# A graph kernel whose one-hot rows are kept in HBM, with the work around three serial turns and one weight product placed elsewhere

## The diff under test

- `hot_d` in HBM holds the one-hot rows of the looked-up chunks. 18 of them are made by ScalarE in the last steps of the first score stage and stored. In the first sum stage these are loaded, and the 15 others are made there and stored; in the second all 33 are loaded, four buffers deep. The third makes all of its 49 as before.
- `BROUGHT` has 16 chunks (19 before), so 33 chunks are looked up (30 before). In the first sum stage `far` is cleared by DMA from a tile of zeros, and no longer by GpSimd.
- In each score stage the last chunk's steps run alone, after all others (`last_alone`). A sigmoid of one column is run ahead of the real one. The second pair of scans in `rowsum_dve` becomes two multiply-adds with run products made once. `h_xc` is signalled earlier by one addition.
- The softmax weights of chunks 32 to 48 are made when the step of chunk 32 (the 33rd) comes, into the bank that held the earlier ones.

```diff
-BROUGHT = [c for c in range(1, T1 // C) if c % 5 in (0, 3)]
+BROUGHT = [c for c in range(1, T1 // C - 2) if c % 3 == 1]
+        hot_d = dram("one_hot_rows", (NC1 - len(BROUGHT), P, C * P), BF16)
+        HOTS = [*OH, *OFF]
+        def last_alone(n, stages, order):
+            for i in range(n - 1):
+                for lag, fn in order:
+                    if i >= lag:
+                        fn(i - lag)
+            done = {fn: n - 1 - lag for lag, fn in stages}
+            for i in range(n - 1, n + max(lag for lag, _ in stages)):
+                for lag, fn in stages:
+                    if lag and done[fn] <= i - lag < n - 1:
+                        fn(i - lag)
+            for lag, fn in sorted(stages, key=lambda stage: stage[0]):
+                fn(n - 1)
...
-        LATER = den[:, 3300:3300 + (T - HELD) * HEADS]
-        WEIGHTS = [(0, HELD, bank[2][:, :]), (HELD, T, bank[3][:, 0:(T - HELD) * HEADS])]
+        WEIGHTS = [(0, HELD, bank[2][:, :]), (HELD, T, bank[2][:, 0:(T - HELD) * HEADS])]
...
             def later_weights(c):
-                for k in ([*range(7)], [*range(7, KC)])[c] if c < 2 else ():
-                    ins = halves_added(pe, 1, k)
-                    if k == KC - 1:
-                        ins.then_inc(signal("sm_back"), 1)
+                if c == HELD // C:
+                    pe.wait_ge(signal("m_z"), c)
+                    for k in range(KC):
+                        ins = halves_added(pe, 1, k)
+                    ins.then_inc(signal("sm_back"), 1)
...
+        EARLY, BATCH = 18, 3
+        LOADED = [EARLY, len(LOOKUPS[1])]
+        def made(c):
+            first = BATCH * (c - FOUND - 4)
+            return range(first, first + BATCH) if 0 <= first < EARLY else ()
+        def hot_store_sp(sp, j):
+            sp.wait_ge(signal("o_hot"), j + 1)
+            sp.dma_start(hot_d[j], HOH[j % BATCH] if j < EARLY else HOTS[j % 4]).then_inc(signal(f"hot_out{j % 2}"), 16)
...
+        def late_hot_act(s_, j):
+            s_.wait_ge(signal(f"o_ids{j % 2}"), 16 * ((j - EARLY) // 2 + 1))
+            s_.activation(HSQ[j % 2], RB[j % 2], ACT.Square, bias=row_of[:, 0:1])
+            s_.drain()
+            s_.wait_ge(signal("o_mm"), j - 3)
+            if j >= EARLY + 4:
+                s_.wait_ge(signal(f"hot_out{j % 2}"), hot_out_need(j % 2, j - 3))
+            s_.activation(HOTS[j % 4], HSQ[j % 2], ACT.Relu, bias=one_c[:, 0:1], scale=-1.0).then_inc(signal("o_hot"), 1)
...
-            cleared = 0
-            for i in range(len(BROUGHT) + 1):
-                if i < len(BROUGHT):
-                    bring_degrees(g, 0, i, top)
-                upto = max(0, BROUGHT[i] - 3) if i < len(BROUGHT) else NC1
-                for c in range(cleared, upto):
-                    g.wait_ge(signal("z_done"), c + 1)
-                    g.memset(far[:, C * c:C * c + C, :], 0.0)
-                cleared = upto
-            g.drain()
+            for i in range(len(BROUGHT)):
+                bring_degrees(g, 0, i, top)
+            g.wait_ge(signal("far_clear"), 16 * NC1)
...
+                def hot_load(j, l=l):
+                    if j >= 4:
+                        sp.wait_ge(signal("o_mm"), LOOKUPS_BEFORE[l] + j - 3)
+                    sp.dma_start(HOTS[j % 4], hot_d[j]).then_inc(signal(f"mask_or_hot{j % 4}"), 16)
...
+                    def clear(c):
+                        sp.wait_ge(signal("z_done"), c + 1)
+                        sp.dma_start(far[:, C * c:C * c + C, :].rearrange("p k f -> p (k f)"), ZERO).then_inc(signal("far_clear"), 16)
+                    staged(NC1, [(0, lambda i: [hot_load(j) for j in due(i) if 4 <= j < (LOADED[l])]), *([] if l else [(0, late_sp)])] + ([] if l else [(4, clear)]) + [(5, store)])
...
-            both(ccol[0:RB1, 0:1], ccol[0:RB1, 1:2])
-            v.tensor_tensor(PF, PF, PB_, ALU.add)
-            v.drain()
-            v.tensor_tensor(PF, PF, MT, ALU.subtract).then_inc(signal("r_total"), 1)
+            v.scalar_tensor_tensor(MR, RUNF, ccol[0:RB1, 0:1], MR, ALU.mult, ALU.add)
+            v.drain()
+            v.scalar_tensor_tensor(PF, RUNB, ccol[0:RB1, 1:2], MR, ALU.mult, ALU.add).then_inc(signal("r_total"), 1)
...
+        def sigmoid_ready(s_):
+            s_.activation(ccol[:, 7:8], one_c[:, :], ACT.Sigmoid)
...
-                staged(NC1, [(0, fill), (1, e2), (2, e3), *dense])
+                steps_ = [(2, e3), (1, e2), *([(0, dense)] if l else []), (0, fill)]
+                hots = [] if l else [(0, lambda i: [hot_make_act(s_, j) for j in made(i)])]
+                last_alone(NC1, [*steps_, *hots], steps_ if l else [*steps_[::-1], *hots])
...
-                staged(NC1, [(0, turn), (1, m1), (2, m2), (3, m3), *([] if l else [(0, seek)])])
+                steps_ = [(3, m3), (2, m2), (1, m1), (0, turn)]
+                if l:
+                    last_alone(NC1, steps_, steps_)
+                else:
+                    last_alone(NC1, [*steps_, (0, seek)], [*steps_[::-1], (0, seek)])
```

More of the change, by code:

```diff
@@ L247, in build @@
         OFF = [SQ[:, b, 2:4].rearrange("p c d f -> p (c d f)").bitcast(BF16) for b in range(2)]
+        HOTS = [*OH, *OFF]
+        HID = [regs[:, 6400 + k * 256:6656 + k * 256].bitcast(BF16) for k in range(4)]
+        HSQ = [regs[:, 7424 + k * 256:7680 + k * 256].bitcast(BF16) for k in range(2)]
+        HOH = [regs[:, 7936 + k * 256:8192 + k * 256].bitcast(BF16) for k in range(4)]
         PICK = [den[:, 1024 + k * 256:1280 + k * 256] for k in range(C)]
@@ L251, in build @@
         MR, PF, PB_, MT, DEGR = [den[0:RB1, 2560 + k * 256:2816 + k * 256] for k in range(5)]
+        ZERO = den[:, 4288:4544]
         B1, B2, CARF, CARB = [den[0:1, 3840 + k * 100:3840 + k * 100 + RB1] for k in range(4)]
@@ L269, in build @@
         SWAP = sb("SWAP", [P, P])
+        runs = sb("runs", [RB1, 512])
+        RUNF, RUNB = runs[:, 0:256], runs[:, 256:512]
         tiny_c = sb("tiny_c", [P, 1])
@@ L587, in norm_third @@
             v.scalar_tensor_tensor(four(XC[:, b]), four(XC[:, b]), 0.0, bc(stat[:, b, 2], F), ALU.max, ALU.mult)
-            v.drain()
+            return v.drain()
         def norm_square(s_, tag, c, b):
@@ L617, in mask @@
                 lo = 0 if c else 1
-                sp.dma_start(MB[c % 4][:, lo:], same0_d[:, 512 * c + lo:512 * c + 512].broadcast_to([P, 512 - lo])).then_inc(signal(f"n_mask{c % 4}"), 16)
+                sp.dma_start(MB[c % 4][:, lo:], same0_d[:, 512 * c + lo:512 * c + 512].broadcast_to([P, 512 - lo])).then_inc(signal(f"mask_or_hot{c % 4}"), 16)
             for c in range(4):
@@ L809, in L0_dve @@
             v.drain()
-            v.tensor_tensor(SL, SL, SQn, ALU.subtract).then_inc(signal("sm_sub"), 1)
+            v.tensor_tensor(SL, SL, SQn, ALU.subtract).then_inc(signal("sm_lg"), 1)
             v.tensor_tensor(HALVES, ident[:, 0:HC * HEADS], ident[:, HC * HEADS:], ALU.add)
@@ L828, in weigh @@
             def weigh(c, b, j):
[L829 to L833, removed]
+                if c % (HELD // C) == 0:
+                    v.wait_ge(signal("sm_back"), c // (HELD // C) + 1)
                 if not early(c):
@@ L839, in scan @@
                 b = c % 2
-                v.wait_ge(signal(f"n_mask{c % 4}"), 16 * (c // 4 + 1))
+                v.wait_ge(signal(f"mask_or_hot{c % 4}"), 16 * (c // 4 + 1))
                 v.wait_ge(signal("m_mm"), c + 1)
@@ L915, in L0_act @@
                 s_.activation(SLk[:, 4 * q:4 * q + n_, :], bank[q % 2][:, 0:n_ * P].rearrange("q (k e) -> q k e", e=P)[:, :, 0:TE], ACT.Copy).then_inc(signal("sm_in"), 1)
-            s_.wait_ge(signal("sm_sub"), 1)
+            s_.wait_ge(signal("sm_lg"), 2)
             s_.activation(SL, SL, ACT.Exp).then_inc(signal("sm_exp"), 1)
@@ L1034, in seek @@
                     seek_dst_pe(pe, e)
-            staged(NCH, [(0, turn_weighed), (1, project), (3, out_proj), (2, seek), (0, later_weights)])
+            staged(NCH, [(0, later_weights), (0, turn_weighed), (1, project), (3, out_proj), (2, seek)])
         def order1_tiles_sp(sp):
@@ L1075, in looked_at, with ids_need, hot_in_need @@
             return lambda i: [j for j, step in enumerate(at_) if step == i]
-        def ids_need(l, j):
-            b = j % 2
-            return 16 * (sum(len(range(b, len(LOOKUPS[k]), 2)) for k in range(l)) + j // 2 + 1)
+        def ids_need(j):
+            return 16 * (len(range(EARLY + j % 2, len(LOOKUPS[0]), 2)) + j // 2 + 1)
+        def hot_in_need(l, j):
+            return 16 * (len(range(j % 4, NCH, 4)) + l * len(range(j % 4, EARLY, 4)) + j // 4 + 1)
+        def made(c):
+            first = BATCH * (c - FOUND - 4)
+            return range(first, first + BATCH) if 0 <= first < EARLY else ()
@@ new lines, in hot_out_need, with hot_id_sp @@
+        def hot_out_need(k, j):
+            return 16 * len(range(k, j, 2))
+        def hot_id_sp(sp, j):
+            c = LOOKUPS[0][j]
+            if j >= BATCH:
+                sp.wait_ge(signal("o_hot"), j - BATCH + 1)
```

(105 more changed lines are left out.)

14 lines of the change are left out of this document (4 added, 10 removed).

## The program it belongs to

```python
for l in range(N_LAYERS):                      # 3
    f1 = relu(x[row] @ nb_W[l] + nb_b[l])
    f2 = relu(x[col] @ self_W[l] + self_b[l])
    h = relu(concat([f1, f2]) @ att1_W[l] + att1_b[l])
    log_alpha = (h @ att2_W[l] + att2_b[l])[:, 0]
    mask = clip(sigmoid(log_alpha) * (ZETA - GAMMA) + GAMMA, 0, 1)
    rowsum = segment_sum(mask, row) + 1e-06
    d_inv_sqrt = clip(rowsum ** -0.5, 0, 10)
    vals = mask * d_inv_sqrt[row] * d_inv_sqrt[col]
    x = segment_sum(vals[:, None] * x[col], row)
    out = out + x
```

## The kernel as it stood

| | us |
|---|---|
| median of 3 runs | 2726.5 (2719.11 to 2726.62) |
| the profiled execution | 2717.77, span 2716.0 |
| first layer, first scatter of rows issued | at 824.97 |
| first turn: last far rows gathered, degrees stored | 1605.87, 1634.98 |
| first sum stage: first degree gather, first of the last two stores of sums | 1635.72 to 1749.60 |
| second turn, second sum stage | 2016.89 to 2038.67, 2038.67 to 2147.94 |
| third turn begins at its last gather | 2413.12 |

### One profiled run, no edit

How to read it: one execution, slowest core, us unless ns; L and a number is a source line. 1 busy time by engine, 2 the same in 40 slices (tenths; PEclk the granted TensorE clock), 3 DMA queues, 4 the chain that set the end, 5 groups by cost and what they waited for, 6 DMA issues and landing times.

```text
span 2716.0 us, 33414 instructions
## 1 busy us (share of the span) xinstructions
PE 1566.2 (58%) x8927; PEld 1234.9 (45%) x8927; DVE 1963.1 (72%) x5428; ACT 1219.6 (45%) x2824; POOL 1858.5 (68%) x1851
## 2 busy tenths in 40 slices
PE   1136766766529991465665446556656465666663
PEld 0125656665426660354554335344445344444442
DVE  6769988999879991455556437688668798667664
ACT  0016666666306660233333338644448644444442
POOL 0037777777786777777777747777757577747776
PEclk9998788888659995678778678888889788876555
DMA  0014444444202222322222113433323433324442
GB/s 8 0 58 130 130 133 135 136 131 140 75 12 63 73 71 50 87 67 60 66 60 56 38 30 80 93 101 105 107 74 88 101 99 107 106 77 119 121 123 77
DMA packets 279713, 230.00 MB, mean 85 GB/s; under 512 B 157728, under 2 KB 209728, under 8 KB 279399
## 3 DMA queue, kind: packets, MB, share of 16 engines
q1 hardware_dynamic: 222439, 188.06, 24.3%
q0 software_dynamic: 57088, 39.80, 7.0%
HBM read 155.18 MB, written 84.31 MB: 88 GB/s over the span
## 4 chain that ended last, share of the span: by engine, by line
POOL 59%; issue 20%; DVE 8%; PE 5%; DMA 3%; DVEq 3%; ACT 2%; SPq 1%; ACTq 0%; POOLq 0%
POOL big L1122 15%; POOL G L1102 14%; POOL regs L2021 7%; POOL out L1129 7%; POOL regs L2012 7%; POOL x_after_layer L696 6%; POOL late L1090 3%; DVE big L1734 2%; DVEq L1733 1%; PE bank L1590 1%; ACT den L1493 1%; DMA x_after_layer<-big,scat_i 1%; DMA XC<-row_of_far_degree 1%; DMA G<-x_after_layer,far_i 1%; POOL big L1113 0%
## 5 line engine op out<-in xcount | busy, mean ns | idle before, releaser
L1122 POOL DMA_INDIRECT big<-layer_rows,late x392 | 400.9, 1023 | 141.6 <-issue 118.8
L2012 POOL DMA_INDIRECT regs<-in_x,G x196 | 198.4, 1012 | 229.7 <-DVEq L1864 170.3
L1590 PE MATMUL bank<-regs,SQ 99*128 99x256 bf16 x1308 | 220.6, 337 | 82.7 <-ACT SQ L1485 78.6
L1129 POOL DMA_INDIRECT out<-G,scat_i x196 | 195.6, 998 | 100.0 <-issue 61.9
L2021 POOL DMA_INDIRECT regs<-in_x,G x196 | 217.0, 1107 | 60.0 <-issue 58.8
L1102 POOL DMA_INDIRECT G<-x_after_layer,own_i x196 | 200.3, 1022 | 64.7 <-issue 58.8
L1102 POOL DMA_INDIRECT G<-x_after_layer,far_i x196 | 196.9, 1005 | 65.5 <-issue 65.5
L696 POOL DMA_INDIRECT x_after_layer<-big,scat_i x196 | 192.6, 983 | 67.5 <-issue 57.3
L1090 POOL DMA_INDIRECT late<-degree_factors,late x152 | 151.5, 997 | 98.1 <-DMA degree_factors<-den 54.8
L1590 PEld LDWEIGHTS bank<-regs,SQ 99*128 99x128 bf16 x1308 | 150.6, 119 | 139.0 <-ACT SQ L1485 94.8
L440 PE MATMUL bank<-regs 128*128 128x128 f32 x784 | 127.2, 313 | 113.5 <-DVE den L398 113.3
(11 more groups left out here) (423 smaller groups left out, 5388.2 us busy)
## 6 DMA issues: line engine op xcount, KB each, us to landing
den<-in_x SPq DMA_DIRECT2D x96, 256.0 KB
x_after_layer<-den SPq DMA_DIRECT2D x96, 256.0 KB, 2.0
regs<-x_after_layer SPq DMA_DIRECT2D x96, 256.0 KB
out<-regs SPq DMA_DIRECT2D x96, 256.0 KB, 2.0
XC<-row_of_far_degree SPq DMA_DIRECT2D x109, 128.0 KB, 3.4
layer_rows<-TS SPq DMA_DIRECT2D x98, 128.0 KB
regs<-row_of_edge SPq DMA_DIRECT2D x82, 128.0 KB
regs<-sought SPq DMA_DIRECT2D x49, 196.0 KB
```

The source lines that it names most:

```text
L1122: ahead(g, l, REVERSED, lambda u, l=l: g.indirect_dma_start(far[:, tile_of(u // C, u % C), :], None, xt_d[l - 1], bass.IndirectOffsetOnAxi ...
L1129: g.indirect_dma_start(out, bass.IndirectOffsetOnAxis(ap=scat_i[1][:, u:u + 1], axis=0), SUM[b][:, k, :], None, bounds_check=top, oob_is_e ...
L1590: ins = pe.matmul(bank[2 + 2 * b + k // 2][:, (k % 2) * 256:(k % 2) * 256 + 256], OH[b][0:RB1 + 1, k * P:(k + 1) * P], TAB[0:RB1 + 1, part ...
L2012: g.indirect_dma_start(GR[:, c % DEEP, k, 0, :], None, a["x"], bass.IndirectOffsetOnAxis(ap=own0[:, c * C + k:c * C + k + 1], axis=0), bou ...
```

## On the chip

Change in run time: +0.62%.

The changed kernel took 2739.13 us, the median of five executions (2735.87 to 2746.93), beside 2722.69 us for the kernel before (2719.11 to 2726.62). The ratio is 1.0062, with a 95% interval of 1.004 to 1.0083: slower by 16 us where 42 us less had been forecast. The execution of the profile is the slowest of the five (2746.93 us, span 2745.1), so the sum of its parts is larger than the difference of the medians.

The account below looks back on a forecast made before the run. Bounds were taken as work ahead of the first scatter, serial chains at the turns, and VectorE in the sum stages once GpSimd is relieved. Gains of 4 + 16 + 13 + 9 = 42 us gave 2684 us, 8 times in 10 between 2666 and 2702.

Parts of the forecast that it names:

- The first scatter, forecast 4.2 us earlier: Before the first row scatter: two batches of later-weight products, 2.81 and 1.38 us, leave the chain and cost nothing at chunk 33.
- The serial turns, forecast 16 us shorter: At the three turns from scores to degrees: 6 us less in the first and 5 in each of the others.
- with the last chunk's steps no longer interleaved: At each turn: not interleaving the last chunk's steps with those of the chunks before gains 2 to 3 us more.
- the new end of the sums of degrees: At each turn: the second pair of scans, 0.75 us each with some overlap, leaves the serial chain.
- The load of the sigmoid's table: At each turn: this load, 1.28 us, leaves the chain; with the second scans gone, about 1.3 us more.
- the 6 us taken for the first turn: First turn from scores to degrees: the gain assumed there, out of 16 us for all three turns.
- The first sum stage, forecast 13 us shorter: First sum stage: fewer GpSimd gathers, no clears and fewer ScalarE one-hots leave 99 us in place of about 112.
- its way to slower: Both sum stages: SyncE's ordered queue holds back one-hots and degree gathers' landings, 30 us more each, 2765 us; slower had chance 0.04.
- VectorE becomes the limit: Sum stages: VectorE's picks, scans, three more lookups, small operations and gaps bound the first at 99 us, the second at 99 to 100.
- its term for gaps: VectorE in the sum stages: some 10 us for small operations and gaps, within the 99 us.
- the second sum stage, forecast 9 us shorter: Second sum stage: ScalarE makes no one-hots, but the VectorE bound of 99 to 100 us, of 109, leaves 9 us.
- GpSimd's 76 gathers of 1.30 us: First sum stage: the chain runs over GpSimd's degree gathers and 13.8 us of clears; 64 gathers without clears take 83 us.

## Looking back

### Why the prediction was wrong

**What made the kernel slower.** Two things, each undone by itself. First, the order of SyncE's list in the first sum stage. The store of a chunk's sums stood behind transfers that wait for others, namely loads of one-hots that wait until TensorE has used a buffer (14.3 us in all) and row numbers that wait for a one-hot which ScalarE makes in that step (25.9 us); and ScalarE, with two buffers for sums, soon waits for that store (17.1 us). The stage took 137.5 us in place of 119.2. With nothing changed but the store put first in the step it took 120.5 us, and the ratio to the kernel before went from 1.0062 to 1.0019. Second, running the last chunk's steps alone: with them interleaved again, and the first thing left in, the first turn went from 37.1 to 32.0 us and the ratio to 1.0021. With both undone the ratio was 0.9958 (0.9943 to 0.9972), and the kernel is faster than before. The one-hot rows in HBM have no part in that gain: without them, and with the small parts of the change alone, the ratio was the same 0.9958.

**The first scatter, forecast 4.2 us earlier: held.** The two batches of weights (2.81 and 1.38 us) left the chain, and the first scatter was issued at 820.3 in place of 825.0 us. One pair of profiles would not show this, since the same stretch took 817.0 to 826.2 us in seven kernels with the same code there. But from the first of the weight products to the first scatter it is 25.8 us in the kernel before and 19.7 to 20.9 in those seven. The 26 products, made at the 33rd chunk now, did not delay the scatters: from the first scatter to the first gather behind them it is 254.0 us in both profiles.

**The serial turns, forecast 16 us shorter: the step that failed was "with the last chunk's steps no longer interleaved", 2 to 3 us gained in each.** In the first turn it lost 5 us. The last chunk could start only when the chunk before was through, and that chunk was late, since ScalarE was making one-hots until 1600.88 us: the last chunk's square started 12.0 us after its last gather was issued, and 6.6 us after it with the steps interleaved. The forecast did not put these 18 one-hots, three to a step, beside the turn at all. It takes both to do the harm: the first turn took 29.9 us with neither one-hots nor the last chunk alone, 30.3 with the last chunk alone, 31.6 and 32.0 with the one-hots, and 36.3 to 37.5 in three kernels with both.

In the second and third turns the last chunk alone gave 16.8 to 19.6 and 19.3 to 23.6 us in four kernels, and interleaved 17.9 to 19.6 and 18.0 to 21.1 in four others. The third is longer because the last gather landed later: from its issue to the last chunk's first product it was 6.0 to 7.4 us in place of 2.5 to 2.9. In the changed kernel TensorE paused 4.14 us for it and came back at a slower granted clock, 0.60 over the turn of 23.6 us; with nothing but the steps interleaved again it was 0.83 and 19.6 us. With the last chunk alone and the small parts of the change but no one-hot rows, a pair of products took 1.22 us behind such a pause (4.08 us) and 0.70 ahead of it. But with the last chunk alone and a pause of 1.09 us the turn took 19.3 us at a granted 0.85. The Trainium skill, in "TensorE: Matmul & The Clock Gate", section "Loop structure matters more than you think", warns that a long wait for a DMA between matmuls makes them run cold; the turns with the pauses of 4 us agree.

Of the other terms, the new end of the sums of degrees held: from the carries' copy to the square root it is 1.33 us in place of 2.66, as forecast. The load of the sigmoid's table, 1.28 us, was forecast to leave the chain at each turn. In the changed kernel it left the first and the third; in the second it stands in the chain in full, ahead of ScalarE's copy of the last chunk's rows. The page "ScalarE: Activation LUTs", section "What ACT_TABLE_LOAD costs", of the Trainium skill gives about 1283 ns for that load, as here. And the 6 us taken for the first turn is more than its terms give, 4.6 to 5.6. With the last chunk interleaved, these small parts and the later weights, put on the kernel before, measured 0.9958, some 11 us of 2727. Their terms alone, without those for the last chunk, come to 12 us of the 20 forecast for both: 4.2, and three times 2.6.

**The first sum stage, forecast 13 us shorter: the limit was named wrongly, and a new wait overlooked.** The forecast took durations engine by engine and read no order of waits between SyncE and ScalarE. It did name SyncE's one queue, in its way to slower, but as a queue that holds back one-hots and degree gathers; what it held back was the store of sums. The traffic was not the cause: the same 18.55 MB passed in 120.5 us once the order was changed. The Trainium skill says in "DMA: Bandwidth & Descriptors", section "Anatomy of one DMA — SWDGE (gpsimd) path", that any semaphore wait happens on the issuing sequencer before dispatch. SyncE's list agrees, where a transfer that is ready stands behind one that is not: the row numbers for a one-hot waited until 1702.09 us and went out at 1702.12, and the store of sums, which had been ready since 1700.69, went out behind them at 1703.48.

**Neither sum stage got shorter even when nothing was in the way: the forecast's "VectorE becomes the limit", 99 us, counted work and not the stage.** Its busy time was right, its term for gaps was not. In the second sum stage, forecast 9 us shorter, ScalarE's busy time fell from 101.9 to 64.5 us and GpSimd's from 75.7 to 63.7, and the stage went from 118.6 to 118.9 us. VectorE's went up from 95.9 to 100.4 us by the three more lookups, and its idle time fell from 22.7 to 18.6: by these sums the extra picks took what the relief gave. VectorE works in a cycle of 6.13 us for three chunks (two looked up, one fetched), which is 100 us for 49, and the rest is the way from the reciprocal to the first pick, 7.4 us, waits of 2.19 and 1.07 us for the degrees of chunks 1 and 4, fetched too early, and the end of the last chunk. With the 19 fetched chunks put back this stage took 116.1 us, which has the right sign but is too near what two profiles differ by to show that VectorE is the limit. That GpSimd's 76 gathers of 1.30 us stood in the chain of the first stage did not make them its only limit: VectorE was close behind, and with GpSimd's busy time down from 89.6 to 63.7 us the stage did not fall below 120.5.

**What stays open.** The two table stages together took 522.5 to 523.8 us in the four kernels with the last chunk alone, whose steps there are also turned round in order, and 517.6 to 520.7 us in the four without; which of the two does it was not separated. Why the last gather of the third turn lands later with the last chunk alone was not tested; a store of 212 KB to `out` is issued beside it in those four kernels, and one of 256 KB in the four others. Nor is it shown that the last chunk alone costs time in all where no one-hots are made beside it: the ratios, 1.0002 with it and 0.9958 without, come from two groups of runs on two chips. Whether the one-hot rows in HBM could pay with the fetched chunks of before and both repairs was not tried.

### What to carry to other kernels

When a queue's list gets new entries that wait for an engine, look at which ready transfer then stands behind them and who waits for it: put the store that frees a buffer first, and what is needed later behind it. Before one item is run alone to shorten a serial end, ask whether the item ahead is sure to be done, what else the engines do just before it, and when its own input lands. Taking work off two engines was worth nothing here, where a third had a cycle just below them; an estimate of a stage needs that cycle times its count and the head and tail, not the busy time alone.

### What the runs showed of the hardware

Stores of 128 KB from the buffers of sums took 2.88 to 4.75 us to land, as far as they stand in the chain of waits, while the first sum stage of the changed kernel moved 141 GB/s in the stretch with late one-hots, and 1.94 to 1.99 us at its end:

```profile
1731.71 4.75 DMA layer_rows<-TS
...
1768.97 1.94 DMA layer_rows<-TS
```

Such landings did little harm by themselves once each store was issued in time: with the store first in SyncE's step the stage took 120.5 us at 154 GB/s, beside 119.2 us in the kernel before.
